# Self-attention heads computed directly in turned form on 32-row tiles, in place of transposes

**Profile.** The page is one execution under the profiler, slowest core; times in us unless marked ns, Lnnn a source line. Parts: engine busy times, 40 slices in busy tenths (PEclk is TensorE's granted clock), DMA queues, the critical chain, the costliest instruction groups (busy, mean ns, idle before and its releaser), DMA issues.

```text
span 2629.4 us, 50503 instructions
## 1 busy us (share of the span) xinstructions
PE 2551.5 (97%) x21584; PEld 2124.8 (81%) x21584; DVE 1185.8 (45%) x2279; ACT 825.1 (31%) x1829; POOL 825.6 (31%) x566
## 2 busy tenths in 40 slices
PE   3899999999999999999999999999999999999998
PEld 3787888888888887888888888888778888878887
DVE  6355555555555556433333333345533444353233
ACT  2133433433433434333333333333223232331110
POOL 2644334344344343011011011012343333342232
PEclk9899999999999999999999999999999999999999
DMA  5121111111111110131011011001132332331012
GB/s 183 60 75 37 54 36 36 54 36 42 48 36 42 48 38 18 50 121 37 21 49 37 21 49 37 13 19 49 63 130 96 128 128 103 114 144 46 27 33 96
DMA packets 69497, 161.39 MB, mean 61 GB/s; under 512 B 21668, under 2 KB 22180, under 8 KB 62119
## 3 DMA queue, kind: packets, MB, share of 16 engines
q1 hardware_dynamic: 61046, 109.14, 12.6%
q0 software_dynamic: 8320, 50.34, 5.4%
HBM read 140.06 MB, written 24.12 MB: 62 GB/s over the span
## 4 chain that ended last, share of the span: by engine, by line
PE 89%; DVE 3%; ACT 1%; POOL 1%; issue 1%; DMA 0%; DVEq 0%; SPq 0%; ACTq 0%
PE proj L113 66%; PE attention L113 12%; PE attention L1252 2%; PE attention L1241 2%; PE turned L113 2%; PE turned L1265 1%; PE turned L1354 1%; DVE w_lo L224 1%; PE attention L1330 1%; PE attention L1344 1%; ACT w_hi L220 1%; POOL xn_slots_dram L934 1%; DVE relu L248 0%; PE turned L1234 0%; DMA xn<-xn_slots_dram 0%
## 5 line engine op out<-in xcount | busy, mean ns | idle before, releaser
L874 POOL TENSOR_TENSOR sin_b<-sin_b,sin_k 128x512 f32<-128x512 f32 x128 | 198.8, 1553 | 509.1 <-DVE sin_b L1601 509.0
L257 POOL TENSOR_TENSOR hidden_lo<-relu,hidden_hi 128x512 fp32r<-128x512 f32 (+1 forms) x144 | 211.6, 1474 | 404.4 <-ACT hidden_hi L253 404.0
L253 ACT ACTIVATE hidden_hi<-relu 128x512 fp32r<-128x512 f32 (+1 forms) x144 | 87.6, 608 | 538.4 <-DVE relu L248 538.4
L113 PE MATMUL attention<-w_hi,hidden_hi 128*128 128x512 f32 x544 | 215.5, 396 | 6.8 <-DVE w_lo L224 4.2
L994 ACT ACTIVATE values<-proj 128x512 f32<-128x512 f32 x128 | 78.2, 611 | 433.9 <-PE proj L113 433.9
L113 PE MATMUL proj<-ctx_hi,wk_hi 128*128 128x512 f32 x512 | 203.3, 397 | 10.0 <-DVE ctx_lo L1586 9.9
L903 POOL TENSOR_TENSOR c_rms_inv<-c_mean_sq,neg_half 128x4 f32<-128x4 f32 x32 | 44.1, 1377 | 537.9 <-DVE c_mean_sq L1694 537.9
L113 PE MATMUL attention<-w_lo,hidden_hi 128*128 128x512 f32 x544 | 212.4, 390 | 0.0
L113 PE MATMUL attention<-w_hi,hidden_lo 128*128 128x512 f32 x544 | 212.2, 390 | 0.0
L113 PE MATMUL proj<-xt_hi,w_qk_hi 128*128 128x512 f32 x512 | 202.9, 396 | 0.4 <-issue 0.4
L113 PE MATMUL proj<-wv_hi,ctx_hi 128*128 128x512 f32 x512 | 203.0, 396 | 0.0
(11 more groups left out here) (270 smaller groups left out, 6010.6 us busy)
## 6 DMA issues: line engine op xcount, KB each, us to landing
ctx_raw<-in_ctx_main_dram SPq DMA_DIRECT2D x32, 1024.0 KB, 5.7
w_qk_raw<-in_w_qk_dram SPq DMA_DIRECT2D x8, 1024.0 KB, 5.3
idle_w<-in_w_dram SPq DMA_DIRECT2D x32, 256.0 KB
w_raw<-in_w_dram SPq DMA_DIRECT2D x8, 1024.0 KB, 4.9
x_res<-in_x_dram SPq DMA_DIRECT2D x4, 1024.0 KB, 12.1
queries_dram<-queries SPq DMA_DIRECT2D x16, 256.0 KB, 2.0
q_pair<-queries_dram SPq DMA_DIRECT2D x32, 128.0 KB, 5.5
w_v_raw<-in_w_v_dram SPq DMA_DIRECT2D x8, 512.0 KB, 4.5
```

The costliest lines, as they stand in the source:

```text
L113: mm = pe.matmul(out, a, b, start=start and n == 0, stop=stop and n == len(passes) - 1)
L253: act.activation(self.split[n % 2][0][:, m, 0:width], self.relu[m % 2][:, 0:width], ACT.Copy).then_inc(self.hi_ready, 1)
L257: gp.tensor_tensor(self.split[n % 2][1][:, m, 0:width], self.relu[m % 2][:, 0:width], f32(self.split[n % 2][0][:, m, 0:width]), ALU.subtract)\
L874: gp.tensor_tensor(part, part, sin_k[:, 0:TKM].unsqueeze(1).broadcast_to([P, 2, TKM]), ALU.mult)\
```

**Old kernel.**

- median of 3 runs: 2628.18 us (2627.98 to 2628.78)
- the profiled execution: 2631.53 us, span 2629.4 us
- mean granted TensorE clock: 0.991 of full speed
- TensorE matmul (PE) busy: 2551.5 us, 97%
- TensorE weight load (PEld) busy: 2124.8 us, 81%
- VectorE / ScalarE / GpSimd busy: 1185.8 / 825.1 / 825.6 us
- share of PE in the chain that ended last: 89%

**Reference program.**

```python
# X: (64, 32, 512); 8 heads; Q1, Q2, K1, K2: 128 wide; V: 256 wide
A1 = einsum('bhqd,bhkd->bhqk', Q1, K1) * scaling
A2 = einsum('bhqd,bhkd->bhqk', Q2, K2) * scaling
attn = softmax(A1) - lam * softmax(A2)
O = einsum('bhqk,bhkd->bhqd', attn, V)
rms = sqrt(mean(O * O, axis=-1, keepdims=True) + EPS)
O = O / rms * rms_scale
O = O * (1.0 - LAMBDA_INIT)
out = einsum('bne,de->bnd', O.transpose(0, 2, 1, 3).reshape(B, N, H * 2 * dh), Wo)
```

**Modification.** The heads are computed twice from the same operands. The first form is the old one (query rows on partitions), now read only by the squares for the norm, straight from PSUM. The second has the roles swapped: 128 channels of the values are the stationary operand (32 key rows by 128 columns), the 32x32 attention block moves, and the result comes out turned (channels on partitions), on 32-row tiles in the other half of the four `attention` banks. The transposes, `c_heads_raw` and its copy are gone; the split into high and low parts reads the new form from PSUM. The scores move to two other banks. After the last stage the order of some steps is changed.

```diff
-    c_heads_raw = at("c_heads_raw", [P, GT, 2 * DH], over="values1")
...
-    c_turned = pair_banks
     c_heads = attention[:, :, 0:2 * DH]
+    c_heads_t = attention[:, :, 2 * DH:4 * DH].rearrange("p s (f j q) -> p f s j q", f=2, q=TQ)
...
-    c_scores = attention[:, :, 2 * DH:2 * DH + 2 * TQ].rearrange("p j (i k) -> p i j k", k=TQ)
+    c_scores = pair_banks[:, 1, 0:2, :].rearrange("p a (j k) -> p a j k", k=TQ)
...
+    def c_head_banks(half):
+
+        return attention[:, 2 * half:2 * half + 2, 2 * DH:4 * DH].rearrange("p s (f c) -> p f s c", f=2)
+
+    def c_out_banks(tile, half):
+
+        return tile[:, :, 2 * half * P:(2 * half + 2) * P].rearrange("p f (s c) -> p f s c", c=P)
...
-            def c_heads_out(n):
-                act.wait_ge(c_pv_done, n + 1)
-                act.wait_ge(c_above_ready, min(n + 2, LAST + 1))
-                act.activation(c_heads_raw[:, :, :], c_heads, ACT.Copy).then_inc(c_heads_read, 1)
-
             def c_squares_of(n):
-                act.wait_ge(c_heads_read, n + 1)
+                act.wait_ge(c_pv_done, n + 1)
                 for s in range(GT):
-                    ins = act.activation(c_squares[:, s, :], c_heads_raw[:, s, :], ACT.Square, accum_out=c_sum_sq[:, s:s + 1])
+                    ins = act.activation(c_squares[:, s, :], c_heads[:, s, :], ACT.Square, accum_out=c_sum_sq[:, s:s + 1])
                 ins.then_inc(c_sq_done, 1)
 
-            def c_out_hi(n, f):
-                act.wait_ge(c_turn_done, 2 * n + f + 1)
-                act.activation(c_out_t[0][:, f, :], c_turned[:, f, :, :].rearrange("p a q -> p (a q)"), ACT.Copy).then_inc(c_out_hi_ready, 1)
+            def c_out_hi(n, half):
+                act.wait_ge(c_pv_done, n + 1)
+                act.activation(c_out_banks(c_out_t[0], half), c_head_banks(half), ACT.Copy).then_inc(c_out_hi_ready, 1)
...
                 if n >= 1:
-                    pe.wait_ge(c_heads_read, n)
-                pe.wait_ge(c_above_ready, n + 1)
+                    pe.wait_ge(c_out_lo_ready, 2 * n)
                 pe.sem_inc(c_attend_begun, 1)
                 for j in range(GT):
                     for s in range(GT):
                         rows = slice(s * TQ, (s + 1) * TQ)
-                        mm = pe.matmul(c_heads[j * TQ:(j + 1) * TQ, s, :], c_attn_t[rows, j, :], c_v[n % 2][rows, j, :],
-                                       start=True, stop=True, tile_position=(s * TQ, j * TQ))
+                        pe.matmul(c_heads[j * TQ:(j + 1) * TQ, s, :], c_attn_t[rows, j, :], c_v[n % 2][rows, j, :],
+                                  start=True, stop=True, tile_position=(s * TQ, j * TQ))
+                for j in range(GT):
+                    for f in range(2):
+                        for s in range(GT):
+                            rows = slice(s * TQ, (s + 1) * TQ)
+                            mm = pe.matmul(c_heads_t[:, f, s, j, :], c_v[n % 2][rows, j, f * P:(f + 1) * P], c_attn_t[rows, j, :],
+                                           start=True, stop=True, tile_position=(s * TQ, 0))
                 mm.then_inc(c_pv_done, 1)
-
-            def c_turn_out(n):
-                pe.wait_ge(c_heads_read, n + 1)
-                if n >= 1:
-                    pe.wait_ge(c_out_lo_ready, 2 * n)
-                for f in range(2):
-                    for s in range(GT):
-                        mm = pe.transpose(c_turned[:, f, s, :], c_heads_raw[:, s, f * P:(f + 1) * P], ident[:, :])
-                    mm.then_inc(c_turn_done, 1)
...
-            c_attend(LAST)
             pe.wait_ge(c_proj_read, 6 * LAST + 5)
             f_hidden(0, (0,))
             pe.wait_ge(c_proj_read, 6 * LAST + 6)
             f_hidden(0, (1,))
             c_output(LAST - 1, HEADS - 1, lambda s: (hid.relu_ready, s + 1))
-            c_turn_out(LAST)
-            ln3_turn(1)
+            c_attend(LAST)
             pe.wait_ge(c_x_added, 4 * LAST - 1)
             f_hidden(0, (2,))
             pe.wait_ge(c_x_added, 4 * LAST)
             f_hidden(0, (3,))
+            pe.wait_ge(c_out_lo_ready, 2 * LAST + 2)
+            ln3_turn(1)
             c_output(LAST, HEADS - 1, lambda s: (hid.relu_ready, s + 3))
```

More of the change, by code:

```diff
@@ L619, in block_bcd @@
     c_pv_done = sem("c_pv_done")
-    c_heads_read = sem("c_heads_read")
     c_sq_done = sem("c_sq_done")
@@ L623, in block_bcd @@
     c_rms_ready = sem("c_rms_ready")
-    c_turn_done = sem("c_turn_done")
     c_out_hi_ready = sem("c_out_hi")
@@ L1052, in c_proj_out, with c_squares_of @@
                 act.activation(dst, proj[m % 2][:, :], ACT.Copy).then_inc(c_proj_read, 1)
-            def c_heads_out(n):
+            def c_squares_of(n):
                 act.wait_ge(c_pv_done, n + 1)
-                act.wait_ge(c_above_ready, min(n + 2, LAST + 1))
-                act.activation(c_heads_raw[:, :, :], c_heads, ACT.Copy).then_inc(c_heads_read, 1)
-            def c_squares_of(n):
-                act.wait_ge(c_heads_read, n + 1)
                 for s in range(GT):
-                    ins = act.activation(c_squares[:, s, :], c_heads_raw[:, s, :], ACT.Square, accum_out=c_sum_sq[:, s:s + 1])
+                    ins = act.activation(c_squares[:, s, :], c_heads[:, s, :], ACT.Square, accum_out=c_sum_sq[:, s:s + 1])
                 ins.then_inc(c_sq_done, 1)
-            def c_out_hi(n, f):
-                act.wait_ge(c_turn_done, 2 * n + f + 1)
-                act.activation(c_out_t[0][:, f, :], c_turned[:, f, :, :].rearrange("p a q -> p (a q)"), ACT.Copy).then_inc(c_out_hi_ready, 1)
+            def c_out_hi(n, half):
+                act.wait_ge(c_pv_done, n + 1)
+                act.activation(c_out_banks(c_out_t[0], half), c_head_banks(half), ACT.Copy).then_inc(c_out_hi_ready, 1)
             def c_exps(n):
@@ L1098, in c_stage @@
             def c_stage(n, h, g, next_head):
-                if n >= 2:
-                    c_out_hi(n - 2, 0)
-                    c_out_hi(n - 2, 1)
                 c_proj_out(n, 0)
@@ L1116, in c_stage @@
                 c_proj_out(n, 4)
-                if n >= 1:
-                    c_heads_out(n - 1)
                 c_exps(n)
                 c_proj_out(n, 5)
+                c_squares_of(n - 1)
+                for half in range(2):
+                    c_out_hi(n - 1, half)
                 if next_head:
                     c_split_hi(act, "v", w_v_raw, w_v, h + 1)
-                if n >= 1:
-                    c_squares_of(n - 1)
             phases(act, phase)
@@ L1155, in _ @@
             c_stages(c_stage)
-            for f in range(2):
-                c_out_hi(LAST - 1, f)
-            act.wait_ge(c_sq_done, LAST)
-            c_heads_out(LAST)
+            f_hi(0, (0, 1))
             act.wait_ge(c_mean_sq_ready, LAST)
             c_squares_of(LAST)
-            f_hi(0, (0, 1))
-            for f in range(2):
-                c_out_hi(LAST, f)
+            for half in range(2):
+                c_out_hi(LAST, half)
+            f_hi(0, (2, 3))
             ln3_hi(1)
-            f_hi(0, (2, 3))
             ln3_hi(2)
@@ L1329, in c_score @@
                             cols = slice(j * P + s * TQ, j * P + (s + 1) * TQ)
-                            mm = pe.matmul(c_scores[s * TQ:(s + 1) * TQ, half, j, 0:TQ], c_qk[:, half, cols], c_qk[:, 2 + half, cols],
+                            mm = pe.matmul(c_scores[s * TQ:(s + 1) * TQ, half, j, :], c_qk[:, half, cols], c_qk[:, 2 + half, cols],
                                            start=True, stop=True, tile_position=(0, s * TQ))
@@ L1343, in c_attend @@
                         rows = slice(s * TQ, (s + 1) * TQ)
-                        mm = pe.matmul(c_heads[j * TQ:(j + 1) * TQ, s, :], c_attn_t[rows, j, :], c_v[n % 2][rows, j, :],
-                                       start=True, stop=True, tile_position=(s * TQ, j * TQ))
-                mm.then_inc(c_pv_done, 1)
-            def c_turn_out(n):
-                pe.wait_ge(c_heads_read, n + 1)
-                if n >= 1:
-                    pe.wait_ge(c_out_lo_ready, 2 * n)
-                for f in range(2):
-                    for s in range(GT):
-                        mm = pe.transpose(c_turned[:, f, s, :], c_heads_raw[:, s, f * P:(f + 1) * P], ident[:, :])
-                    mm.then_inc(c_turn_done, 1)
+                        pe.matmul(c_heads[j * TQ:(j + 1) * TQ, s, :], c_attn_t[rows, j, :], c_v[n % 2][rows, j, :],
[6 more added lines that the diff above has]
+                                           start=True, stop=True, tile_position=(s * TQ, 0))
+                mm.then_inc(c_pv_done, 1)
             def c_output(n, h, ring_free):
@@ L1390, in c_stage @@
                     c_output(n - 2, (n - 2) // GROUPS, lambda s: (c_proj_read, 6 * n + 1 + s))
+                if n == 2 or n == LAST:
+                    pe.wait_ge(c_out_lo_ready, 2 * n - 2)
                 if n in (1, 2):
-                    pe.wait_ge(c_heads_read, n - 1)
-                    pe.wait_ge(c_above_ready, n)
                     ln_turn(n + 1, range(GT))
```

(24 more changed lines are left out.)

**After the run.** Run time went up by 1.6%.

The changed kernel took 2669.26 us (median of 4 runs, 2668.09 to 2670.92) against 2628.48 us for the kernel before (median of 4). The ratio is 1.0155 with a 95% interval of 1.0137 to 1.0173: 40.8 us slower.

What follows compares the result with a forecast made beforehand. TensorE, with PE work in 97% of the span, was taken to bound the kernel: 2628 - 27 (transposes) + 58 (new matmuls) = 2659 us, lowered to 2655 us for partly hidden loads; range 2614 to 2700 us.

Steps and rivals of the forecast that it cites:

- TensorE on the path, ScalarE off it: Whole kernel: PE work fills 97% of the span, so the eviction to `c_heads_raw` that ScalarE loses lies off the path.
- The new matmuls, said to cost 1.8 us a stage and 58 us: Self-attention stages: each row tile works alone through 16 loads of 107 ns, 1.7 us, with a change of tiling 1.8.
- The transposes, said to be worth 0.85 us a stage and 27 us: Self-attention stages: eight transposes removed, 0.79 us to the next projection, whose own start is a little late behind them.
- Slightly less, as the loads may hide in part under the head matmuls ahead: Start of the new matmuls in each stage: partly hidden loads bring the sum from 2659 to 2655 us.
- The waits moved at the end are worth 2 us either way: End of the stages: the moved waits could add or save 2 us.
- The way to the other side: New matmuls: loads pack, 64 records at 10 ns or below, 0.5 to 0.65 us a stage, 2620 us; chance of faster 0.25.

**Why the prediction was right in direction and short in size.**

**The main cause.** TensorE bounds the kernel, and the change puts 32 fp32 matmuls with a stationary of 32 rows by 128 columns into each of 32 stages, in place of eight transposes. An fp32 matmul leaves two loads and two passes here, so they bring 64 weight loads of 128 columns a stage, 16 on each of four 32-row tiles of the array, and these loads set their time: 1.93 us a stage, 62 us in all. With these matmuls alone left out the kernel took 2605.4 us, 63.8 us less than the changed kernel and 22.4 us less than the kernel before. So the change without its new matmuls is a gain of 22 us, and the new matmuls are a loss of 64 us: together the 41 us measured. (Of the 64, 62 are the blocks themselves and 1.7 a fall of the clock in the last stage, below.)

**TensorE on the path, ScalarE off it: right.** The large copy of the heads is gone and ScalarE works 36 us less (825.1 to 789.1 us). No gain from it is seen at the end: what the change gained without its new matmuls, 22 us, is less than the 29 us of the transposes alone.

**The new matmuls, said to cost 1.8 us a stage and 58 us: right in mechanism, 4 to 6 us short.** The step was: loads of one row tile follow each other at 107 ns (0.83 ns a column), four tiles overlap, 16 x 107 = 1.7 us and 0.1 us for the change of tiling. The trace has 112 ns from load to load of a tile, 16 x 112 = 1.79 us, and 0.14 us besides, of which no run shows the parts. Three runs hold the parts apart. With the load cut to 80 columns and nothing else, the same 64 records took 1.29 us, so the columns count and not the records. With double the moving columns they took 1.96 us, so the moving side hardly counts. With the matmuls of one tile put behind each other they took 8.1 us, 5.9 us if the part at half clock is counted at full clock, so the overlap of tiles is real and carries the 1.93 us. The Trainium skill, page "TensorE: Matmul & The Clock Gate", section LDWEIGHTS (loading the stationary operand), gives a load P / 1.2 ns by its P columns, and says that 32 rows take as long as 128; an estimate from that page is 107 ns for 128 columns. The trace agrees on the rows (a load record of 32 rows lasts 186 ns, one of 128 rows 188 ns) and nearly on the pace, with 112 ns from start to start on a 32-row tile.

**The transposes, said to be worth 0.85 us a stage and 27 us: right in the stage, too much for the kernel.** A stage without the new matmuls is 0.90 us shorter than before. Over 32 stages this would be 29 us; measured were 22.4. Of the missing 6 us the trace without the new matmuls places 4.3: 2.7 in the longer waits behind the stages (below) and 1.6 in stages where TensorE took some 0.2 us longer.

**"Slightly less, as the loads may hide in part under the head matmuls ahead": this step failed.** The 4 us taken off there are not to be found: the new matmuls begin 0.65 us after the head matmuls, exactly where the scores began before, and the weight loader stood idle for 0.41 us a stage ahead of them instead of starting on their loads.

**"The waits moved at the end are worth 2 us either way": this step was low.** The forecast put them at nothing in its sum; they cost 2.8 us, and 4.4 us in the profiled execution, with a fall of the clock that not every run had. In the last stage TensorE waits 2.33 us for the low part of the turned heads, where it had waited 1.53. Idle time in the list of PE's waits (us in total, times, longest), before and then after:

```profile
PE proj L113 <- DVE out_t_lo L1705: 1.5, 1, 1.5
```
```profile
PE proj L113 <- DVE x_res L1715: 2.7, 1, 2.7
...
PE proj L113 <- DVE out_t_lo L1688: 2.3, 1, 2.3
```

Behind that wait the granted clock, the share of TensorE's 2.4 GHz that it was let run at, was 0.72 on the mean of 6 us. The windows of the changed kernel there (us; busy time and instructions of PE, PEld, DVE, ACT, POOL; granted clock; DMA share, GB/s), its timeline, and the window behind the same wait in the run without the new matmuls:

```profile
1822.00:1828.00 6.00, 3.78 (x17) 2.81 (x15) 4.07 (x14) 2.46 (x7) 1.99 (x2) 1.00 0.07 29
1828.00:1834.00 6.00, 5.89 (x19) 4.78 (x20) 2.70 (x4) 0.00 (x0) 0.00 (x0) 0.72 0.38 146
1834.00:1840.00 6.00, 6.00 (x37) 5.19 (x36) 5.86 (x15) 2.13 (x5) 0.00 (x0) 1.00 0.01 3
```
```profile
1828.11 0.77 PE L113 MATMUL proj<-w_o_hi,out_t_hi 128*128 128x512 f32 x1 [2.33 <-DVE out_t_lo L1688]
```
```profile
1770.00:1776.00 6.00, 5.97 (x28) 4.99 (x29) 4.13 (x7) 0.00 (x0) 0.00 (x0) 1.00 0.38 146
```

6 us at 0.72 are 1.7 us lost. With the wait 0.8 us longer, this is the 2.4 us by which the last stage grew beyond the others. The fall does not belong to the wait as such: with the same wait (2.3 us) the clock fell also in the run with 80 columns, but it stayed at 1.00 in the runs without the new matmuls, with double the moving columns and with one tile at a time. With double the moving columns the last stage lasted 29.92 us instead of 31.53, and that is most of the 2.4 us by which this kernel was faster than the changed one. The second new wait, 2.7 us for the residual add, stands after the last stage. The new order there takes out two blocks of transposes, worth 1.8 us, and puts in one block of the new matmuls, 1.93 us. It should have stayed about even and grew by 2.0 us: against the new wait stand 1.6 us of older ones that went or shrank (0.6 for the attention weights, 1.0 for the ReLU). The clock fell behind the new wait as well (0.72 over 6 us), but the kernel before lost about as much behind a later wait (0.77 and 0.94), where the changed kernel kept 1.00.

All in all: 58 became 62 to 64, 27 became 22, and the 4 us taken off for hidden loads were not there. So 27 us of loss became 41, inside the range of 2614 to 2700 us, which is wide and reached below the kernel before. The way to the other side, that only the issue of records binds and not the width of their loads, is closed by the run with 80 columns: with as many records the block took 1.29 us instead of 1.93.

**What to carry to other kernels.**

A small matmul with a wide stationary operand and few moving columns cost on TensorE what its stationary operand costs to load: count the loads, take their columns (112 ns for 128 here), divide by the row tiles that overlap. Where the loads are narrow this is only a lower bound: the scores, 64 loads of 32 columns, took 0.70 us, 11 ns a record, and what binds them was not tested. Swapping the roles, so that a result comes out turned, changes which operand pays; here the narrow side (32 columns of attention, 0.65 us a stage) went to the moving operand and the wide side (128 columns of values) to the loads. Eight transposes at 0.9 us beat 32 such matmuls at 1.93 us, and 36 us less work on ScalarE bought nothing that can be seen while TensorE was at 97%.

If matmuls are small and tiled, order them so that neighbours lie on different row tiles. That order alone was worth 268 us here (one run), more than half of it by the clock (next section).

**What the runs showed of the hardware that was not expected.**

With the new matmuls ordered one row tile at a time, the granted clock fell while TensorE was busy without a gap: from 1.0 to 0.5 during the matmuls, at about 1892.4 us in a block that began at 1888.80, and back at about 1902.6 us, among the projections. The scores behind each of these blocks took the same 1.08 us instead of 0.76. With the four tiles in turn, the same matmuls kept 1.00 from 1040 to 1800 us. The stage grew by 34.13 - 25.56 = 8.57 us: 6.2 in the block itself, 0.3 in the scores and 2.1 in the 24 value matmuls behind it (5.04 us instead of 2.98), the last two by the clock alone. With the 2.2 us by which the half clock stretches the block itself (8.1 us against 5.9), 4.6 of the 8.57 us a stage are clock and not loads.

Short matmuls in a dense row now and then stop for no reason that the profile names. In the changed kernel the scores took 1.01 to 1.09 us instead of 0.76 in three stages, two of them 128 us apart (1304 and 1432 us). In the run with 80 columns there were gaps of 1.1 to 1.4 us, some of them 126 us apart (1298.8 and 1424.9 us). The page of the changed kernel counts 118 instruction DMAs where the kernel before had 104. That the supply of instructions is behind it is a guess that no run tested.

The clock can fall or not behind one and the same wait. TensorE stood still for 2.3 us ahead of the output projection in the last stage of all five kernels with the new order; behind it the granted clock was 0.72 over 6 us in the changed kernel and with 80 columns, and 1.00 without the new matmuls, with double the moving columns and with one row tile at a time. These are single profiled executions, and what decides it stays open.
